# Attention contexts loaded by dimension and then head, and reciprocals of the softmax sums taken in four pieces

## What was changed

Each context tile is loaded in two halves of 8 heads by 16 dimensions. Before, the 128 partitions of a half went by head and then dimension (outermost dimension 8); now by dimension and then head (outermost dimension 16). Two things follow the new sequence: W_o is loaded with its rows in it, as two DMAs instead of one, and the 0/1 matrix is made in it. Apart from that, each of the four reciprocals of 128 x 512 is done in four pieces of 128 columns, one per expert block, so that an inversion is nine operations instead of six and all four take 36 blocks instead of 24.

```diff
-    SUMS_AT, INVERT_AT, INV_OPS = 4, 12, 6
+    SUMS_AT, INVERT_AT, PIECES = 4, 12, 4
+    INV_OPS = PIECES + 2 * PARTS - 1
...
             rows = ctx_dram[t].rearrange("g (h e) t -> (g h) e t", h=GH)
             for c in range(DC):
-                sp.dma_start(c_sb[:, t % CR, c], rows[c * H // DC:(c + 1) * H // DC, 0:HD]).then_inc(c_loaded[t % CR], 16)
+                sp.dma_start(c_sb[:, t % CR, c], rows[c * H // DC:(c + 1) * H // DC, 0:HD].rearrange("h e t -> e h t"))\
+                    .then_inc(c_loaded[t % CR], 16)
...
             if n == 8:
-                sp.dma_start(w_o_sb[:], w_o.rearrange("(c p) n -> p c n", p=P)).then_inc(wo_loaded, 16)
+                for c in range(DC):
+                    sp.dma_start(w_o_sb[:, c], w_o.rearrange("(c h e) n -> c e h n", c=DC, e=HD)[c]).then_inc(wo_loaded, 16)
...
-                nc.gpsimd.affine_select(out=choose_head[:].rearrange("p i (h d) -> p i h d", d=HD),
-                                        in_=choose_head[:].rearrange("p i (h d) -> p i h d", d=HD),
-                                        compare_op=ALU.not_equal, fill=1.0, base=0,
-                                        pattern=[[-H // DC, TS * DC], [-1, H // DC], [0, HD]],
+                by_head = choose_head[:].rearrange("p i (d h) -> p i d h", d=HD)
+                nc.gpsimd.affine_select(out=by_head, in_=by_head, compare_op=ALU.not_equal, fill=1.0, base=0,
+                                        pattern=[[-H // DC, TS * DC], [0, HD], [-1, H // DC]],
                                         channel_multiplier=1).then_inc(head_chosen, 1)
...
             inv, part = sums[:, k], inv_parts[:, :, k]
-            if step == 0:
+            if step < PIECES:
                 dve.wait_ge(sums_loaded, 16)
+                piece = inv[:, step * TOK // PIECES:(step + 1) * TOK // PIECES]
+                nc.vector.reciprocal(piece, piece).then_inc(inverted, 1)
+                return
+            dve.wait_ge(inverted, i)
+            n, rest = divmod(step - PIECES, 2)
+            if rest:
+                nc.vector.tensor_tensor(inv, inv, part[:, n], ALU.subtract).then_inc(inverted, 1)
             else:
-                dve.wait_ge(inverted, i)
-            if step == 0:
-                nc.vector.reciprocal(inv, inv).then_inc(inverted, 1)
-            elif step in (1, 3, 5):
-                nc.vector.tensor_copy(part[:, step // 2], inv).then_inc(inverted, 1)
-            else:
-                nc.vector.tensor_tensor(inv, inv, part[:, step // 2 - 1], ALU.subtract).then_inc(inverted, 1)
+                nc.vector.tensor_copy(part[:, n], inv).then_inc(inverted, 1)
...
-        pe.wait_ge(wo_loaded, 16)
+        pe.wait_ge(wo_loaded, 16 * DC)
```

## The computation

```python
xn = _layernorm(x, axis=-1)
# attention: q, k, v split in 16 heads of 16, rope on q and k
scores = jnp.where(causal, -jnp.inf, jnp.einsum('bhqd,bhkd->bhqk', q, k))
attn = jax.nn.softmax(scores / jnp.sqrt(jnp.float32(hd)), axis=-1)
ctx = jnp.einsum('bhqk,bhkd->bhqd', attn, v)
s = ctx.transpose(0, 2, 1, 3).reshape(b, s, d_out) @ W_o
# experts: the best of 8 per token
h = jnp.einsum('bsd,ehd->bseh', xn, w_fc)
h = jnp.where(h >= 0, h, 0.5 * h) ** 2
g = _silu(jnp.einsum('bseh,edh,bse->bsd', h, w_proj, onehot))
x = x + s * g
```

## Where the time went without the edit

| | |
|---|---|
| time, median of 3 runs | 2382.63 us (2381.94 to 2383.34) |
| the profiled execution's own time | 2382.36 us |
| its span | 2380.6 us |
| mean granted TensorE clock | 0.981 of full speed |
| busy share of the span | PE 94%, DVE 86%, ACT 73%, POOL 41% |
| expert blocks with the inversion | from about 2010 to 2172 us |
| output tiles | from about 2172 us to the end |

### Its profile

One profiled execution on the slowest core, in us unless ns is written; L12 is line 12 of the kernel. 1 busy time (PEld: TensorE's weight loads), 2 busy tenths in 40 slices (PEclk: granted clock), 3 DMA queues, 4 the chain that ended last, 5 costly groups with the idle time before them and its releaser, 6 DMA issues. The chain is left out here.

```text
span 2380.6 us, 86989 instructions
## 1 busy us (share of the span) xinstructions
PE 2243.9 (94%) x34337; PEld 1250.7 (53%) x34349; DVE 2041.1 (86%) x5699; ACT 1729.4 (73%) x4127; POOL 972.1 (41%) x1126
## 2 busy tenths in 40 slices
PE   7999994999999999999999999999999998998877
PEld 6777771444444444444444444444444445786655
DVE  7999989899999999999999999999999993744646
ACT  6777771888888888888888888888888886552000
POOL 6999996112223233232322323223232223224645
PEclk9999995999999999999999999999999999999999
DMA  6989885555543534434353443434444324896998
GB/s 216 293 291 301 299 277 165 167 185 199 174 126 108 153 104 133 126 118 143 105 177 115 128 133 110 147 105 135 125 125 135 108 80 125 299 323 206 285 281 292
DMA packets 258007, 423.53 MB, mean 178 GB/s; under 512 B 33728, under 2 KB 168128, under 8 KB 257472
## 3 DMA queue, kind: packets, MB, share of 16 engines
q1 hardware_dynamic: 245312, 384.41, 50.9%
q0 software_dynamic: 12288, 33.57, 4.2%
HBM read 226.50 MB, written 189.79 MB: 175 GB/s over the span
## 5 line engine op out<-in xcount | busy, mean ns | idle before, releaser
L934 DVE CUSTOM_DVE_ANT_0 dump<-ps_rows,mask 128x384 bf16<-128x384 f32 (+7 forms) x2048 | 1462.7, 755 | 108.9 <-issue 95.7
L909 ACT ACTIVATE probs<-ps_cols 128x512 f32<-128x512 f32 (+3 forms) x3072 | 1313.4, 498 | 214.7 <-PE ps_cols L1047 202.9
L1047 PE MATMUL ps_cols<-q_st,k_st 99*32 99x512 bf16 (+3 forms) x12288 | 881.0, 328 | 5.9 <-DMA q_st<-max_T 3.1
L994 PE MATMUL ps_rows<-k_st,q_st 96*32 96x384 bf16 (+3 forms) x12288 | 823.5, 331 | 15.4 <-DVE row_max L934 7.6
L881 POOL TENSOR_SCALAR_AFFINE_SELECT probs<-probs 128x512 f32<-128x512 f32 x512 | 325.5, 636 | 1105.2 <-ACT probs L909 1105.2
L1023 PE MATMUL ps_ctx<-probs,v_st 128*32 128x512 f32 (+3 forms) x6144 | 630.9, 486 | 0.9 <-POOL probs L881 0.8
L1047 PEld LDWEIGHTS ps_cols<-q_st,k_st 99*32 99x32 bf16 x12288 | 316.6, 95 | 402.2 <-ACT probs L909 258.6
L994 PEld LDWEIGHTS ps_rows<-k_st,q_st 96*32 96x32 bf16 x12288 | 280.7, 95 | 377.0 <-DVE row_max L934 281.0
L1023 PEld LDWEIGHTS ps_ctx<-probs,v_st 128*32 128x32 f32 x6144 | 166.0, 110 | 58.0 <-POOL probs L881 2.4
L934 DVE DVE_READ_ACCUMULATOR2_ANT row_max<- 128x1 f32 x2048 | 171.2, 84 | 0.1
L1363 PE MATMUL ps_t<-w_o_sb,cT 128*128 128x256 f32 x512 | 126.3, 403 | 33.4 <-DVE cT L1282 33.4
(11 more groups left out here) (115 smaller groups left out, 2195.5 us busy)
## 6 DMA issues: line engine op xcount, KB each, us to landing
parts_dram<-parts SPq DMA_DIRECT2D x64, 768.0 KB, 4.1
q_st<-parts_dram SPq DMA_DIRECT2D x384, 128.0 KB
k_st<-parts_dram SPq DMA_DIRECT2D x384, 128.0 KB
ctx_dram<-ctx_raw SPq DMA_DIRECT2D x128, 256.0 KB, 3.8
xs_dram<-zeros SPq DMA_DIRECT2D x36, 512.0 KB, 4.9
xs_sb<-xs_dram SPq DMA_DIRECT2D x72, 256.0 KB, 6.7
g_dram<-g_sb SPq DMA_DIRECT2D x72, 256.0 KB, 5.9
v_dram<-v_sb SPq DMA_DIRECT2D x32, 544.0 KB, 5.0
```

The source lines that it names most:

```text
L909: nc.scalar.activation(probs[:, k % PB, h, 0:w], ps_cols[(GH * k + h) % CB][:, 0:w], ACT.Exp).then_inc(exp_done, 1)
L934: nc.vector.tensor_tensor_reduce(out=dump[:, done % 2, 0:n], in0=ps_rows[:, 512 * bank:512 * bank + n], in1=mask[:, S - n:S], scale=1.0, s ...
L994: mm = nc.tensor.matmul(ps_rows[a:a + VW, 512 * (bank + c):512 * (bank + c) + w], q_st[r][0:KS, i // IB, q0 + a:q0 + a + VW], k_st[r][0:KS ...
L1047: mm = nc.tensor.matmul(ps_cols[(GH * k + h) % CB][a:a + VW, 0:w], k_st[r][:, j // IB, k0 + a:k0 + a + VW], q_st[r][:, c, h * 512 + q0 - 5 ...
```

## A guess before measuring

The prediction took reciprocal stalls on VectorE to bound the expert blocks and the SP queue the output stage while contexts load. 5 + 12 = 17 us less gave 2366 us, range 2351 to 2380.

## Timing with the edit

Change in run time: -1.2%.

The changed kernel takes 2352.01 us (2351.21 to 2354.91), before it was 2382.28 us in the same comparison; the ratio is 0.9876, 95% interval 0.986 to 0.9891. The profiled execution took 2354.91 us, its span is 2353.2 us, 27.4 us shorter than before.

What follows compares the result with a forecast made beforehand.

Steps and rivals of the forecast that it cites:

- the pair was held back because it used part of the DMA engines: Output stage, SP queue: a pair of context loads, outermost dimension 8, holds it 5.60 us as if using part of the engines.
- The reciprocals: 5 us: Expert blocks: cutting four reciprocals in pieces removes four stalls of some 1.3 us, about 5 us, all on the path.
- the 0.85 estimated as a quarter of 3.34: Expert blocks, VectorE: each reciprocal piece should take about 0.85 us and fit into a block's slack.
- The strongest other way: Rival: DMA system already full, spreading gains nothing, reciprocals' five microseconds lost in store waits; about 2382 us; no separate chance.
- the sum: Whole kernel: 5 us from the reciprocals plus 12 us from the output stage, 17 us.
- The output stage: 12 us forecast: Output stage while contexts load: shorter SP holds gain 12 us, since not all of 3.5 us a tile comes through.
- 1.3 us on each of some nine tiles: Output stage: of 3.5 us less on SP per tile, 1.3 us counted as gain, 12 us in all.
- a pair of context loads should have held the SP queue about 2 us instead of 5.60: Output stage, SP queue: with outermost dimension 16 the hold falls to about 2 us, like the load of x.
- the loop over the gates would take over: Output stage: the gate loop, whose waits are 42.9 us already, becomes the limit, so not all SP savings come through.

## Afterwards

### Why the prediction was right, and where it was short

**The main cause.** The kernel became 30 us faster (2382.3 to 2352.0 us) mainly because the context loads have an outermost dimension of 16 instead of 8. That sequence alone, with the reciprocals left whole, took 2359.4 us against 2380.6 us before, a ratio of 0.9914. With the change complete but each load cut into two of 8 dimensions by 8 heads, the same rows on the same partitions, the time was 2378.0 us; cut into two of 16 dimensions by 4 heads it was 2350.3 us. What counts is the size of the outermost dimension, not where the rows fall and not how many DMAs there are. The traces show what it does: with 8 a context load's data landed in eight parts, with 16 in sixteen (by the updates of its semaphore in the trace). With 8 a gate store behind a pair of them had half of its sixteen parts landed after 2.5 us and the last after 9.1 us, with 16 half after 4.3 and the last after 5.3 us. That the pair was held back because it used part of the DMA engines, as the prediction supposed, is borne out.

The Trainium skill (DMA: Bandwidth & Descriptors, "Why a DMA increments its semaphore by 16 and not by 1") says that a transfer is spread over the largest number of engines, up to 16, that divides the slowest dimension of both sides. By that rule half of the engines carried all context; the eight parts agree with it, and so do the times of the two runs with split loads. As an estimate by that page of the Trainium skill, an output tile of 512 KB each of context, x, gates and result would put 160 KB on eight engines and 96 KB on the others, 0.8 of an even load; the measured rates stand at 274 to 325 GB/s, 0.84.

**The reciprocals: 5 us, right in the mechanism, not by themselves.** The prediction took four stalls of TensorE of about 1.3 us off the path by cutting each reciprocal in four. With the pieces a reciprocal step lasts 0.94 us, not the 0.85 estimated as a quarter of 3.34, and it fits: the stalls, which lengthened the intervals between gate activations by 5.7 us in all, are gone. But the pieces alone, with the loads as before, gave a ratio of only 0.9991 (2 us, with an interval that reaches to no gain). The gap in the step was that the faster blocks ran into another limit at once: buffers whose stores had not landed; beyond the 0.48 us that a gate activation waits in any case, the waits for stores grew from 7.0 us over five blocks to 8.8 over eight. The strongest other way had said that the 5 us would be lost again in later waits for stores, and for the pieces alone that came true in part; in the whole change it did not, since the new loads removed that limit. With the sequence already changed, the expert blocks went from 140.4 to 134.8 us by the pieces, 5.6 us, close to the 5 forecast. The two parts together gain 1.24% of the time, alone 0.09% and 0.86%; what they gain beyond their sum is little more than the intervals of these ratios.

**The missing term: late stores in the expert blocks.** The prediction counted the context loads only in the output stage. But 14 tiles of context are loaded between the expert blocks, and before, one half of a gate store issued behind them came late: the stores landed after 8.2 us (median, 2095 to 2150 us), after the change after 5.3 us, while the DMA system moved 332 and then 354 GB/s. The blocks lost 7.0 us to this before, 0.6 after; the sum had no term for it. The expert blocks shortened by 12.0 us in all (146.8 to 134.8), where 5 were forecast.

**The output stage: 12 us forecast, 15.8 measured.** The prediction counted 1.3 us on each of some nine tiles. The number of tiles was about right: from the first output store to the 6th the change gains 0.3 us, from the 6th to the 16th 20.1 us, behind that nothing. The gain of a tile was mis-sized: it measured 2.0 us (8.23 to 6.22 us from store to store). The hold was mis-sized the other way: a pair of context loads should have held the SP queue about 2 us instead of 5.60, and it still holds it 3 to 4.4 us in the tiles from 2215 to 2260 us. A DMA system that moves 325 GB/s there instead of 274 may be the reason; no run shows it. Of the 19.8 us gained by the 18th store 4.0 went back in the tiles behind. Before, tiles that had waited for x drained quickly there, but with the new sequence of loads alone, where VectorE waits only 1.7 us for x, nothing went back; why the whole change loses these 4 us stays open, and its profiled execution was 2.9 us slower than the median of its runs.

That the loop over the gates would take over, as forecast, is what the profile shows: the waits of VectorE for x (42.4 us) have left the list, those for gathered gates rose from 42.9 to 69.7 us, and the chain runs gather, landing, multiplication, next gather. Whether a further lead of the gathers would gain time was not tried.

Expert blocks 12.0 and output stage 15.8 us make the 27.4 us by which the profiled span shortened, within 0.4 us. The forecast of 17 us had the right direction and the right mechanism for both its parts; what it lacked was that a transfer over part of the engines delays every other transfer that shares them, the gate stores too. The measured 2352.0 us lies only 1 us inside the range of 2351 to 2380: that it holds owes more to the width of the range than to the sum, which was 13 us short.

### What to carry to other kernels

Where the DMA system sets the pace, a load whose outermost dimension is 8 can be worth rewriting to 16, even if the permutation has to be carried into a weight and a 0/1 matrix: here that was worth some 20 us alone on 64 loads of 256 KB, and the way to the first output store did not get longer (31.9 us before and with it). The mean DMA share (0.91 in the stretch) did not show the fault. Signs of it were neighbours that landed late though fewer bytes were moved (8.2 us at 332 GB/s, 5.3 at 354), and most plainly a transfer of which half landed early and half late. A long hold of the queue alone is no sure sign: the pair of context loads still held it 4.31 us when the fault was gone. A small gain on one engine can be worth nothing until the limit beside it is gone, so test the parts both alone and together.

### What was not expected of the hardware

The DMA share reached 1.07 in stretches where 325 to 351 GB/s were moved, so a share near 0.9 did not mean a full system. A store of 256 KB landed after 8.2 us while 332 GB/s were moved, and after 5.3 us while 354 GB/s were moved; what differed was the shape of another transfer. A context load with outermost dimension 8 landed in eight parts, one with 16 in sixteen. A reciprocal of 128 columns took 0.94 us and one of 512 columns 3.34 us.
